# New issue order from a host-side scheduler: engine start times, later loads, lower TensorE durations, other turns

**Profiler page.** The page is one execution under the profiler, slowest core; times in us unless marked ns, Lnnn a source line. Parts: engine busy times, 40 slices in busy tenths (PEclk is TensorE's granted clock), DMA queues, the critical chain, the costliest instruction groups (busy, mean ns, idle before and its releaser), DMA issues.

```text
span 1231.2 us, 29283 instructions
## 1 busy us (share of the span) xinstructions
PE 997.6 (81%) x10327; PEld 751.0 (61%) x10327; DVE 824.8 (67%) x3027; ACT 552.6 (45%) x1083; POOL 520.9 (42%) x527
## 2 busy tenths in 40 slices
PE   5658769966697979987867669997787598898998
PEld 4547657755465757765544447774554367676776
DVE  5586547765476848877878558657888766525574
ACT  2214333642354655554545424564544534464533
POOL 2546666760161441241464523535377320217440
PEclk9769888997888989997989879998987899998999
DMA  8647696678656397823613786796621787675774
GB/s 202 205 149 216 192 261 182 189 205 228 167 166 148 106 245 170 196 92 64 134 41 112 191 218 166 214 251 161 145 61 56 170 246 182 179 205 151 230 206 136
DMA packets 159157, 210.38 MB, mean 171 GB/s; under 512 B 22532, under 2 KB 120068, under 8 KB 157956
## 3 DMA queue, kind: packets, MB, share of 16 engines
q1 hardware_dynamic: 144164, 178.08, 55.2%
q0 software_dynamic: 14848, 30.44, 8.6%
HBM read 142.37 MB, written 72.35 MB: 174 GB/s over the span
## 4 chain that ended last, share of the span: by engine, by line
PE 36%; DMA 14%; SPq 14%; DVE 13%; issue 12%; POOL 6%; ACT 4%; ACTq 0%; POOLq 0%; DVEq 0%
PE tile_ps L1327 8%; PE tile_ps L1319 7%; DMA xs_sb<-xs 6%; PE o_ps L1421 5%; DMA ys<-y_sb 4%; POOL xs L808 4%; DVE mx_raw L1222 3%; PE score_ps L1381 3%; POOL yg L822 2%; PE score_ps L1327 2%; PE score_ps L1282 2%; SPq L754 2%; ACT hid L855 2%; PE score_ps L1406 2%; SPq L700 2%
## 5 line engine op out<-in xcount | busy, mean ns | idle before, releaser
L808 POOL DMA_INDIRECT xs<-xn_r,slots x232 | 228.4, 984 | 268.9 <-DVE slots L1076 204.9
L822 POOL DMA_INDIRECT yg<-ys,y_slots x232 | 224.2, 966 | 189.1 <-DVE y_slots L1138 69.3
L1222 DVE TENSOR_REDUCE mx_raw<-score_ps 128x6 f32<-128x768 f32 x256 | 244.1, 954 | 61.3 <-PE score_ps L1282 59.5
L864 ACT ACTIVATE prob<-score_ps 128x768 f32<-128x768 f32 x256 | 207.6, 811 | 151.4 <-PE score_ps L1282 146.7
L855 ACT ACTIVATE hid<-tile_ps,wt 128x256 f32<-128x256 f32 x340 | 142.7, 471 | 211.8 <-PE tile_ps L1319 209.5
L1327 PE MATMUL tile_ps<-wt,hid 128*128 128x128 f32 x1360 | 198.4, 292 | 12.4 <-ACT hid L855 10.4
L1327 PEld LDWEIGHTS tile_ps<-wt,hid 128*128 128x128 f32 x1360 | 174.4, 200 | 31.7 <-ACT hid L855 23.3
L1319 PE MATMUL tile_ps<-xf,wt 128*128 128x256 f32 x584 | 163.5, 406 | 1.2 <-ACT xf L845 1.1
L1148 DVE TENSOR_TENSOR y_sb<-tile_ps,wt 128x256 f32<-128x256 f32 x170 | 71.8, 422 | 121.9 <-PE tile_ps L1327 102.2
L1381 PE MATMUL score_ps<-k_st,q_st 52*128 52x128 bf16 (+1 forms) x1024 | 91.6, 260 | 32.1 <-DVE mx_raw L1222 21.4
L1302 PE MATMUL tile_ps<-id_f,xs_sb 128*128 128x128 f32 x292 | 62.2, 304 | 68.2 <-DMA xs_sb<-xs 46.0
(11 more groups left out here) (144 smaller groups left out, 1501.0 us busy)
## 6 DMA issues: line engine op xcount, KB each, us to landing
wt<-wall_dram SPq DMA_DIRECT2D x206, 321.0 KB
xs_sb<-xs SPq DMA_DIRECT2D x158, 128.0 KB
ys<-y_sb SPq DMA_DIRECT2D x158, 128.0 KB
q_st<-zq SPq DMA_DIRECT2D x32, 384.0 KB
k_st<-zk SPq DMA_DIRECT2D x32, 384.0 KB
xs<-zeros_dram SPq DMA_DIRECT2D x54, 128.0 KB, 2.6
zq<-q_part SPq DMA_DIRECT2D x16, 384.0 KB
zk<-k_part SPq DMA_DIRECT2D x16, 384.0 KB
```

Of the source, the lines that this page charges most:

```text
L808: nc.gpsimd.indirect_dma_start(out=xs[g], out_offset=bass.IndirectOffsetOnAxis(ap=slots[:, n % R_BUFS, a * TT + tt:a * TT + tt + 1], axis= ...
L822: nc.gpsimd.indirect_dma_start(out=yg[:, n % 2, a, tt, :], out_offset=None, in_=ys[g], in_offset=bass.IndirectOffsetOnAxis(ap=y_slots[:, n ...
L864: nc.scalar.activation(prob[:, h:h + 2, b, :, :].rearrange("p h s n -> p h (s n)"), score_ps[:, 2:4, 0:3 * P], ACT.Exp).then_inc(exp_done, 1)
L1222: nc.vector.tensor_reduce(out=mx_raw[:, b, pair, :, :], in_=score_ps[:, 0:2, 0:3 * P].rearrange("p a (s n) -> p a s n", n=P), op=ALU.max, ...
```

**Old kernel.**

| | before |
|---|---|
| time, median of 3 (us) | 1233.86 (1231.26 to 1237.69) |
| profiled execution, its own time (us) | 1232.97 |
| its span (us) | 1231.2 |
| mean granted TensorE clock | 0.902 |
| PE (matmul) busy | 997.6 us, 81% |
| DVE busy | 824.8 us, 67% |
| ACT busy | 552.6 us, 45% |
| POOL busy | 520.9 us, 42% |
| DMA | 210.38 MB, mean 171 GB/s |

**Computes.**

```python
def ffn(x):                                  # E = 8 experts, HID = 256, top 2
    logits = x @ Wr + br
    topv, topi = jax.lax.top_k(logits, 2)
    sel = jax.nn.one_hot(topi, E).sum(-2) > 0
    gates = jax.nn.softmax(jnp.where(sel, logits, neg_inf))
    h = relu(einsum('btd,edh->bteh', x, W1) + b1)
    return einsum('bte,bteh,ehd->btd', gates, h, W2) + gates @ b2
def attn(x):                                 # 16 heads of 8, 256 tokens a sequence
    Q, K, V = heads(x @ Wq.T + bq), heads(x @ Wk.T + bk), heads(x @ Wv.T + bv)
    s = Q @ K.T / sqrt(8), causal, with decay -(i - j)
    return (softmax(s) @ V) @ Wo.T + bo
x = x + 0.5 * ffn(layernorm(x))
x = x + attn(layernorm(x))
x = x + 0.5 * ffn(layernorm(x))
```

**Patch.** Five things, none of which alters what is computed. (1) The scheduler's engines start free at 4.0 to 9.6 us instead of 0. (2) The zeros of the idle tiles (one DMA a group) become a step of the sequence, `load_idle`, behind which the first tile load of each group comes in the scheduler's account. (3) Chunks 8 to 15 of x are loaded only once the scatter of chunk 2 of wave 1 has been issued, the twelve loads of the q and k rows once that of chunk 1 has; SP has no wait for this, the order in `SEQ` alone holds it back. (4) TensorE's durations in `PARTS` are 6 to 8% lower. (5) Other turns in `DUE`, and `SLACK` 0.02 instead of 0.05.

```diff
 PARTS = {
-    "load_x": (("sp", 0.6), ("dma", 5.0)), ...
+    "load_idle": (("sp", 3.8), ("dma", 4.0)), "load_x": (("sp", 0.6), ("dma", 5.0)), ...
...
-    "tile_up": (("pe", 1.0), ("act", 0.95)), "tile_down": (("pe", 1.05), ("dve", 0.45)), ...
+    "tile_up": (("pe", 0.93), ("act", 0.95)), "tile_down": (("pe", 0.98), ("dve", 0.45)), ...
...
-    "score_max": (("pe", 0.62), ("dve", 0.96)), ... "score_exp": (("pe", 0.62), ("act", 0.82)), "pv": (("pe", 1.55),),
+    "score_max": (("pe", 0.58), ("dve", 0.96)), ... "score_exp": (("pe", 0.58), ("act", 0.82)), "pv": (("pe", 1.44),),
...
-DUE = {"prepare": 22.9, "route_1": 124.5, "next_1": 0.0, "route_2": 0.9, "tiles_1": 42.1, "tiles_2": 43.9, "gather_1": 0.0, "gather_2": 108.0, "maxima": 53.1}
-REACH, SLACK = 0.25, 0.05
+DUE = {"prepare": 19.1, "route_1": 115.9, "next_1": 0.0, "route_2": 7.6, "tiles_1": 42.1, "tiles_2": 25.1, "gather_1": 0.0, "gather_2": 179.0, "maxima": 76.4}
+REACH, SLACK = 0.25, 0.02
...
-    if kind in ("load_rest", "load_rows"):
+    if kind in ("load_rest", "load_rows", "load_idle"):
         return -80.0
...
-    rows += [[("load_x", c) for c in range(4, NC)], ...]
+    rows += [[("load_idle",)], [("load_x", c) for c in range(4, NC)], ...]
...
-    ended, free = {}, {e: 0.0 for e in ("pe", "dve", "act", "pool", "sp")}
+    ended, free = {}, {"pe": 9.6, "dve": 5.0, "act": 5.0, "pool": 4.0, "sp": 7.5}
...
-        if kind == "ln_stats":
+        if kind == "load_x" and s[1] >= 8:
+            need.append((("scatter", 1, 2, TT - 1), "pool"))
+        elif kind == "load_rows":
+            need.append((("scatter", 1, 1, TT - 1), "pool"))
+        elif kind == "ln_stats":
...
             elif t == 0:
-                need.append((("tails", g), "dma"))
+                need += [(("tails", g), "dma"), (("load_idle",), "dma")]
...
-            for g in range(NG):
-                sp.dma_start(xs[g][E * STRIDE[g]:ROWS[g], :], zeros[:, :]).then_inc(idle_cleared, 16)
             coming = {}
...
+                if s[0] == "load_idle":
+                    for g in range(NG):
+                        sp.dma_start(xs[g][E * STRIDE[g]:ROWS[g], :], zeros[:, :]).then_inc(idle_cleared, 16)
```

More of the change, by code:

```diff
@@ L64 @@
 PARTS = {
-    "load_x": (("sp", 0.6), ("dma", 5.0)), "load_rest": (("sp", 1.8), ("dma", 4.0)), "load_rows": (("sp", 2.4), ("dma", 7.0)),
+    "load_idle": (("sp", 3.8), ("dma", 4.0)), "load_x": (("sp", 0.6), ("dma", 5.0)), "load_rest": (("sp", 1.8), ("dma", 4.0)), "load_rows": (("sp", 2.4), ("dma", 7.0)),
     "ln_stats": (("dve", 2.0),), "ln_rstd": (("pool", 1.05),), "ln_apply": (("dve", 1.4),), "seed": (("pool", 1.3),),
-    "transpose_x": (("pe", 0.75), ("act", 0.65)), "split_x": (("dve", 1.15),),
@@ L68 @@
-    "route": (("pe", 1.0), ("dve", 0.2)), "gate": (("dve", 2.5), ("act", 0.25)), "gate_end": (("dve", 0.8),),
-    "prefix": (("pe", 0.4), ("dve", 1.2)), "scatter": (("pool", 2.55), ("dma", 2.2)),
+    "transpose_x": (("pe", 0.7), ("act", 0.65)), "split_x": (("dve", 1.15),),
+    "route": (("pe", 0.93), ("dve", 0.2)), "gate": (("dve", 2.5), ("act", 0.25)), "gate_end": (("dve", 0.8),),
+    "prefix": (("pe", 0.37), ("dve", 1.2)), "scatter": (("pool", 2.55), ("dma", 2.2)),
     "table": (("dve", 2.6),), "tails": (("sp", 6.5), ("dma", 2.8)),
-    "tile_load": (("sp", 1.3), ("dma", 3.0)), "tile_x": (("pe", 0.45), ("act", 0.4)),
@@ L72 @@
-    "tile_up": (("pe", 1.0), ("act", 0.95)), "tile_down": (("pe", 1.05), ("dve", 0.45)), "tile_store": (("sp", 0.55), ("dma", 2.2)),
+    "tile_load": (("sp", 1.3), ("dma", 3.0)), "tile_x": (("pe", 0.42), ("act", 0.4)),
+    "tile_up": (("pe", 0.93), ("act", 0.95)), "tile_down": (("pe", 0.98), ("dve", 0.45)), "tile_store": (("sp", 0.55), ("dma", 2.2)),
     "find": (("dve", 0.85),), "gather": (("pool", 2.55), ("dma", 2.2)), "combine": (("dve", 2.8),), "store": (("sp", 0.6),),
-    "project_q": (("pe", 1.25), ("act", 0.6), ("dve", 0.7)), "split_q": (("act", 0.55), ("dve", 0.72)),
@@ L75 @@
[L75 to L79, removed]
@@ L80 @@
-    "project_o": (("pe", 1.0), ("dve", 0.7)),
+    "project_q": (("pe", 1.16), ("act", 0.6), ("dve", 0.7)), "split_q": (("act", 0.55), ("dve", 0.72)),
+    "project_k": (("pe", 1.16), ("act", 0.6), ("dve", 0.7)), "split_k": (("act", 0.55), ("dve", 0.72)),
+    "project_v": (("pe", 0.93), ("dve", 1.15)), "bounce_out": (("sp", 3.6), ("dma", 5.0)), "bounce_in": (("sp", 2.2), ("dma", 10.0)),
+    "score_max": (("pe", 0.58), ("dve", 0.96)), "split_max": (("dve", 1.4),), "send_max": (("pe", 0.37), ("act", 0.55)),
@@ L81 @@
+    "post_max": (("sp", 3.3), ("dma", 2.2)), "score_exp": (("pe", 0.58), ("act", 0.82)), "pv": (("pe", 1.44),),
+    "take_pv": (("act", 0.6),), "normalise": (("pe", 0.6), ("dve", 0.55)), "transpose_o": (("pe", 0.6), ("act", 0.65)),
+    "project_o": (("pe", 0.93), ("dve", 0.7)),
 }
@@ L128, in chains @@
     rows = [[(k, 1, c, n) for k in ("ln_stats", "ln_rstd")] for c, n in STATS_1]
-    rows += [[("load_x", c) for c in range(4, NC)], [("load_rest", i) for i in range(4)], [("load_rows", i) for i in range(3)]]
+    rows += [[("load_idle",)], [("load_x", c) for c in range(4, NC)], [("load_rest", i) for i in range(4)], [("load_rows", i) for i in range(3)]]
     for w in (1, 2):
```

**After the run.** Run time went down by 3.4%.

The changed kernel takes 1193.57 us (median of three, 1189.1 to 1193.93) against 1233.86 before: a ratio of 0.9659 over the runs (0.967 of the two medians), 95% interval [0.9606, 0.9713], faster by 40 us. Its profiled execution spans 1187.3 us.

A forecast was written before the change was run, and what follows sets the result against it. TensorE was taken as the bound, 997.6 us of matmul in a 1231 us span. From 1234 us, 11 go at the start, zero for turns and durations, the tail left as is: 1223 us, range 1200 to 1243.

The forecast's parts named there:

- The term for the start: First 110 us: waits of 11.1 us for dense weights and 11.7 for normalised x, 22.8 together; half goes, 11 us.
- That TensorE is the bound, and gaps and clock all there is to gain: Whole kernel: TensorE bounds it, 997.6 us of matmul in 1231; reordering gains only from its gaps or lower-clock stretches.
- the zero: Turns and durations, 300 to 1100 us, TensorE idle 139.6 us in short waits: priced at zero, 15 us either way.
- the forecast held likeliest: Whole kernel: faster than before, chance 0.57, likeliest time 1223 us.
- The way to slower that was named: Second wave's gathers, 71 units later, end behind the last tile: 20 us added, about 1243 us; chance of slower 0.22.

**Why the prediction was right about the start's mechanism and wrong about the size.**

The forecast was 1223 us, 11 us less than before, in a range of 1200 to 1243; the kernel took 1193.57, 40 us less.

**The main cause of the gain** is the new order of the second wave's work against the last chunks of attention, above all the turn of its gathers and combines (179 units for 108). By TensorE's idle time the late part weighs most: of the 30.7 us that went, 5.6 lie in the first 110 us and 24.7 between 300 and 1100 (the same stretches of both spans). In the kernel before, the exponentials of attention stood still for 46.9 us between chunks 13 and 14. Chunk 14 was late since its normalisation (`xn`) was: the last of its inputs was there at 815.9 us (`rstd`, from GpSimd), the buffer that it writes was free once the transposes of chunk 13 had ended, at 845.5, and VectorE took it up at 944.6.

```profile
814.89 1.02 POOL L799 TENSOR_TENSOR rstd<-var_eps,minus_half 128x4 f32<-128x4 f32 x1 [1.19 <-DVE var_eps L960]
844.86 0.66 PE L1335 MATMUL shared_ps<-id_f,xn 128*128 128x128 f32 x4
944.57 1.14 DVE L978 TENSOR_SCALAR xn<-xres,mv,rstd 128x128 f32<-128x128 f32 x4
```

In those 99 us VectorE was busy for 83, 38.3 of them with maxima, and five combines of the second wave ran. In the changed kernel the same step ran as soon as the transposes of chunk 13 had ended:

```profile
842.70 1.11 DVE L983 TENSOR_SCALAR xn<-xres,mv,rstd 128x128 f32<-128x128 f32 x4 [1.28 <-PE shared_ps L1340]
```

So chunk 14's transposed x was there at 949.7 us before and at 873.1 after, and the pause was 7.2 us. With that one number put back into the changed kernel, the pause was 63.2 us, the last exponential came 47.4 us later, and 36 us of the 40 were lost (ratio to the kernel before 0.9952 for 0.9659). There the wait stood one step further on: chunk 14's transposed x was ready at 876.9 us, and VectorE took it up at 934.5, after three combines and the maxima of chunks 12 and 13; in the changed kernel it waited 5.3 us. The Trainium skill, Perfetto Trace Analysis, section Tensor Engine Instruction (MATMUL, LD_WEIGHTS), calls ScalarE, VectorE and GpSimd strict FIFO. The trace agrees: for those 57.6 us the step's input was there, and VectorE, busy for 49.3 of them, ran what stood ahead of it. The combines are 6.9 us of that and the maxima 21.0; how the scheduler came to put maxima ahead as well was not followed. In `turn_of` that step of chunk 14 has the turn 16 x 14 - 30 = 194, and the combine of chunk c 16c + 108, which is below 194 up to chunk 5, or 16c + 179, which is below it for chunk 0 alone.

**That turn is a cause only in company.** Put alone into the kernel before, it closed the pause to 2.6 us and ended attention 79 us earlier, yet the kernel was 1.3% slower: the tiles that had filled the pause were left for the end, and what follows the last exponential grew from 82.7 to 177.1 us (36 tiles of scattered chunks end there, for 5 before). In the changed kernel that tail is 81.0 us, with 1 such tile; there the tiles' turn is earlier as well (25.1 for 43.9). That this is what keeps the tail short was not tried alone. With all turns put back, the changed kernel was 2.6% slower than before, with both the pause (49.4 us) and a tail of 118.6. Nor is a closed pause enough: with the start undone and the scheduler run anew it was 4.0 us, and the kernel was no faster than before.

**That TensorE is the bound, and gaps and clock all there is to gain, was right.** PE's idle time fell by 30.7 us, its busy time by 13.2 at a higher clock (0.916 for 0.902).

**The term for the start was right in its mechanism; its size is not settled.** The forecast was that half of 22.8 us of waiting in the first 110 us goes, 11 us, since half of x, the q/k rows and the idle zeros leave the first burst of DMA. Those waits are 9.6 us after (7.6 for weights, 2.0 for normalised x), so 13.2 went; but TensorE's idle time in those 110 us fell by 5.6 only, from 37.9 to 32.3. With the loads put early again and all else in the changed kernel's order, the waits for weights rose from 7.6 to 18.9 us and the kernel lost about 15 us: chunk 0 of attention came 15 us later, the end of the span 17. There the loads stood further ahead of the weights than in the kernel before, where that wait was 11.1, so 15 us is no measure of what the late place gained against it. And another order can make such waits good: with the start undone and the scheduler run anew, both were back, at 27.4 us, and chunk 0 of attention ended at 228.2 us, for 226.7 in the changed kernel and 249.8 in the kernel before.

**The step that failed is the zero** put on the new turns and durations, with a spread of 15 us. The 139.6 us of PE's idle time from 300 to 1100 us were read as many short waits without a common cause. They became 114.9, and the one turn of the gathers, among those priced at zero, was worth 36 us in the changed kernel. That the kernel came out faster, as the forecast held likeliest, owes more to this term than to the start that was counted on, and is so far luck. The pause of 46.9 us in the exponentials was in the trace of before to be found; no list of TensorE's waits names it, since TensorE worked on tiles meanwhile (it was busy 31.65 of the 40 us from 980 to 1020). The question to put was not what PE waits for, but which step of the attention chain came late and what stood ahead of it in its queue.

**The way to slower that was named** (the later gathers pile up behind the last tile, 20 us) did not happen in the changed kernel: what follows its last exponential is 1.7 us shorter than before, and its last combine starts at 1156.9 us, ahead of the end of its last tile at 1183.8. A pile behind attention was real with the turn alone, but it was of tiles, not of gathers.

**What stays open.** The parts do not add up: undoing the gathers' turn costs about 36 us, the late loads 15, TensorE's durations 14, the start with a new run of the scheduler 50, and all turns with `SLACK` 74, of a gain of 40. Each undoing but that of the loads makes another order of the whole, and that order has losses of its own: with the start undone chunk 0 of attention was as early as in the changed kernel, and chunk 13 came 47 us later. How much of the gain is the new rules and how much is one good order found among many was not separated. `SLACK`, `tiles_2`, `maxima` and the start times were not tried alone.

**What to carry to other kernels.**

A list of waits does not show a step that is ready and stands behind other work in an in-order queue; follow the chain that must end last, chunk by chunk, and look for the place where it pauses while the busiest engine works on. Moving filler work out of its way pays only if the filler still finds a place before the end: read the stretch behind the chain's last step together with the hole. When a greedy scheduler on the host makes the order, undoing a part makes a new order everywhere; to price one part, keep the sequence and move only the steps in question, to the place that they had.

**What the runs showed of the hardware that had not been expected.**

Waits at the start cost more than themselves. With the same order and only the loads early, PE was busy 14.78 of the 30 us from 30 to 60, at a granted clock of 0.66; in the changed kernel 21.39 us at 0.87. The records of the clock hold two levels, 1.2 and 2.4 GHz, and these are means over the stretch. The two kernels run the same matmuls in the same order, so their traces can be laid side by side: the 398th matmul ends at 118.7 us with the loads early and at 104.5 in the changed kernel. Of these 14.2 us, 11.0 are idle time of TensorE, and 3.2 are busy time: the same 398 matmuls took 76.1 us for 72.8.
